# Gates of the feed-forwards and expert tiles: silu on ScalarE, or tanh with one more product on VectorE

### What does this kernel compute?

```python
# layer 0, mixer: gated feed-forward of width 1024
uv = y @ w_swiglu.T
u, g = jnp.split(uv, 2, axis=-1)
return x + u * jax.nn.silu(g) @ w_out.T
# layer 1, feed-forward: a shared one of width 352, and 8 experts of width 176, 2 for each token
g = jax.nn.silu(jnp.einsum('th,efh->tef', x, w_gate)) * jnp.einsum('th,efh->tef', x, w_up)
y = y + _swiglu_mlp(x, sw_gate, sw_up, sw_down).reshape(b, s, h)   # silu(x @ wg.T) * (x @ wu.T) @ wd.T
```

### What was edited?

The gate g is computed as g * (1 + tanh(g / 2)) / 2. ScalarE gives the tanh, a new VectorE instruction gives (tanh + 1) * g from the gate's bank, and the old product takes the factor 1/2 and the second scale. Counts of the product's semaphores double. The gate's bank is released by the new instruction, no longer by the activation. ORDER and BANKS have new strings for all engines.

```diff
@@ ORDER and BANKS: new strings
...
             if tile[0] == "H":
                 _, which, u, i, kind = tile
-                return (silu_ok if kind == "g" else h_ok), hidden_first[which, u] + i + 1
+                return h_ok, 2 * (hidden_first[which, u] + i) + (1 if kind == "g" else 2)
...
                 if kind == "gu":
-                    return hs_ok, m_tile[r, tile[3], tile[4]] + 1
+                    return hs_ok, 2 * m_tile[r, tile[3], tile[4]] + 2
...
@@ ScalarE, chain H
-                            act.activation(sg[0:m, n % SR, :], g[0:m, :], ACT.Silu, scale=IWS).then_inc(silu_ok, 1)
+                            act.activation(sg[0:m, n % SR, :], g[0:m, :], ACT.Tanh, scale=0.5 * IWS).then_inc(silu_ok, 1)
...
-                            act.wait_ge(h_ok, n + 1)
+                            act.wait_ge(h_ok, 2 * n + 2)
...
@@ ScalarE, chain M
-                            act.activation(hs[m_pair[r, p] % 2][:, a, :], m_bank(r, "gu", p, a)[:, 0:F1], ACT.Silu,
-                                           scale=IWS).then_inc(hs_silu, 1)
+                            act.activation(hs[m_pair[r, p] % 2][:, a, :], m_bank(r, "gu", p, a)[:, 0:F1], ACT.Tanh,
+                                           scale=0.5 * IWS).then_inc(hs_silu, 1)
...
@@ VectorE, chain H
                         dve.wait_ge(silu_ok, n + 1)
+                        dve.scalar_tensor_tensor(out=h, in0=h, scalar=1.0, in1=hidden_bank(which, u, i, "g")[0:m, :],
+                                                 op0=ALU.add, op1=ALU.mult).then_inc(h_ok, 1)
+                        yield
                         dve.wait_ge(hidden_in, hidden_full[which, u, i, "u"])
-                        dve.scalar_tensor_tensor(out=h, in0=hidden_bank(which, u, i, "u")[0:m, :], scalar=IWS,
+                        dve.wait_ge(h_ok, 2 * n + 1)
+                        dve.scalar_tensor_tensor(out=h, in0=hidden_bank(which, u, i, "u")[0:m, :], scalar=0.5 * IWS * IWS,
                                                  in1=h, op0=ALU.mult, op1=ALU.mult).then_inc(h_ok, 1)
...
@@ VectorE, chain M
                             v = hs[m_pair[r, p] % 2][:, a, :]
-                            dve.scalar_tensor_tensor(out=v, in0=m_bank(r, "gu", p, a)[:, F1:2 * F1], scalar=IWS, in1=v,
+                            dve.scalar_tensor_tensor(out=v, in0=v, scalar=1.0, in1=m_bank(r, "gu", p, a)[:, 0:F1],
+                                                     op0=ALU.add, op1=ALU.mult).then_inc(hs_ok, 1)
+                            dve.wait_ge(hs_ok, 2 * m_tile[r, p, a] + 1)
+                            dve.scalar_tensor_tensor(out=v, in0=m_bank(r, "gu", p, a)[:, F1:2 * F1], scalar=0.5 * IWS * IWS, in1=v,
                                                      op0=ALU.mult, op1=ALU.mult).then_inc(hs_ok, 1)
```

More of the change, by code:

```diff
@@ L138 @@
 ORDER = {
[L139 to L157, removed]
-            "MMMMMMMMMMMMMMMMMMMMMMMMMMMMMMMMMM"),
@@ L159 @@
[L159 to L178, removed]
-}
@@ L180 @@
[L180 to L187, removed]
+    "PE": ("AAAAAAAAAAAAAHHHAAHHAAAAAAHAHHAHHHHAHAAHHHHHHHHHHHHAAHHHAAAAAAAHKKHAHKKAHAAHHHHHHHHHHHHKHKHHKKAAHHAA"
+            "AAAAAHHAHHHHHALHAAHLHHLLLHHHLHHHLHHLHHLLKKHAHKKAHHAHHALAHKAKALAHAHHHLHKKAHLHHAHLAALHHLHLHHHRRHRHRRLL"
+            "RHAAHHHHRHHHRRHRAHKKAHKKHHHRKKHAHRAKKAHAAHHHRHAHRHHLHARAAHRRHHRHHHLLHHLLLLQAAHHAARRAAHHHHHHLLLHLHAAH"
+            "HKKHHHLKKHLHHAHKAKLHHKKHHLAHHALHRALHLHHLRRHHHHRRMRRHAAMHLLMMAAMRMMMAMHHHKKHLRKKRHHHKHKQRMMMHMHMMHHRK"
+            "KMRMAAMHHHMHRMMAAMHHRAMMHMLMLHMMHLHMAHAMMLAHRRRHLHMRMMLHHMMLHHMLHLLMHRRMMHMHHKKHHMHLMHKKHMHMLMMHKLKM"
+            "HMMHHLHKKMMHMMLHLHMMLHHMMHMLKKHMMHHMMHHKKMMLMLMRHLHHMHKHKMQMMHHMMKKMHHMHHMMHHMMMMHRRMHMMLLMRLMLRMMRM"
+            "MLMRLMMHMMHLLRRRMHRLMLMMKKMMMMMKKLLMRRLRMMRMLMMMMLRMMMMMMMMMMMMRRLLRKLKMMMMMMMMLLMRRLMRMMHHMMMMMQMHM"
+            "MMKKMMHMHMMMHMRRMMRRMRMRHMMHHMRRMMHRMMRMMMMMMMHHHHRMRMMMMMRMMMRMMMMMMRMMMMMHHMMMMRRRMMHMMMMHMMRRMMMR"
+            "MMMMMQHHHHMMMHHMMMHHMMMHMMMMMMMMMMMMMMMMMMMMMMMMMMMMMMMMMMMM"),
@@ new lines @@
+    "ACT": ("AAAWWWWWWWWWWWWWAAAAAAAWWWWAAAWWWWWWWWWWWWAAAWAAWAAAAAAAWWHHAAHAWAAWAAAHHAAAAHHHHAAAHAAHHHAHHAAAHAAA"
+            "HAAHHAAAAAAAAAAHHKKAKHHAAAAHHAHHAAAHKHAAAKHHKHAAHAAAAAAAAAAHHHHALHHAALAAHLLLLLLAHALALALHHHLHHLAAAHLL"
+            "HLLKLLKLLLALLLLLKALHLALHAHAALAHKAKAHLLKAAAHHLLHHLLALHHAAAAHAARAARHAAARRHHRRLLRRRRAHARHRHRHHRRHRRHRKK"
+            "RARRARARKRRRRAHKRKHHRARKRHAAHRRAAAHHRRHHRRAHRHAAAALHAAAHLALHAAALHLLHLLLLALAAAARRAALAHALHHLHHLLLLHLLL"
+            "LALALLLLLKLKLHLLHHHKLLAHKHKKLLHHHLLALHHAARAAHARRHHAAAAAARHMRRHRRRRRAAMLLMMRAAMAAMMMAMRHHKKRHRRRLRRKR"
+            "RHHKHKRMRMRRRRMRMRHMMRKRHRHMMAAMRRHHMMRMRAAAMHHMMMLMRLRHMMHLLRMAHHMAAMLLAAALLMHMAHAMALLLLLMMHLLAMHAL"
+            "LMLLHLLRLMMRLLLLLMLKKLHHLMHLMHHKHMMLLMMKKMHKMLLMHLLHMMLHMMHMMHHMMMKKHHMMMMHHMKMLMLMRLHHMKHKMHMMKHMMM"
+            "MHMMHMMMMRRHMMMLLMHHRRLMLLLMRRMRRMMLMLRRLMLMLLLMMRRRHRMLLRLLMLLRLLMLMRKRRMRMRMRKLLLLLRRLRRRKMMMRRLRR"
+            "LLMMLLMRRMMMLLRRMLLMMMMRRMMMMMRMLMMKKMMMMMMMMLLMRRMLMMHMRMMMMMHMKMMMMMHMMMMRRMMRRRRMHRMRRHRMHMRRMRMM"
+            "HMRMRRMMRRRRRMRRRRRMMMMRRRRHHMRHMMMMMRRMMMMMMRRMMMMHMRMMMRRMMMHMMMMMMMMMRRMMMMRMMMMHHMMMHMMMHHHMMMMM"
+            "MMMMMMMMMMMMMMMMMMMMMMMMMMMMMMMMMM"),
@@ new lines @@
+    "DVE": ("WAAAWWWWWWWWWWWWWWWWWWWWAWWAWWWWAAAAAWAAWAAWAAWAWWAWHAAHHHWWWHHHAHAHHAAAAAHAAHAAHAAHAHHAHHHAAHHHKKKK"
+            "KHKHKAAKKKAAAAAHAAHAAHAAHAHKHHHKHAHKKKKAAHHKHKKKHKKHAKHAHKHLAAAAALAAHAALAAHALHLLHLHLLHLHLLHLHLHKLALL"
+            "KKLAHHKKALKHLHLKLLHLHLKLLHLHLKHLLHLKLAKKHALHKHAAAAAKAAKAAKAALALLRLHHLRHKKLLRAHRHLARALRKRHRRHRHRRHRHR"
+            "HHKHKRRKKRHRHKKKKRHRHRHKHKRRHRKRKRRHRKRKHKHRRARHRARHAAAAALAAKAAHAAKAHLRLRLLHLRRHHRHKAQAARQLQRLHLRLRL"
+            "HLLHLHLLHLHLHKHKLLKLKLHHLKKLHLHLHKKLKLKLHLLALHKHALKLHLHLKLKHKHLKKAAHKRAAALAAKAAHAARALLRRRRLHLHHKHKLA"
+            "MLRAARMRMMRKLRMMMMLRRKKRHRHRHRHRKKLHLHKKLKKHRHRQMQQMMHMRHRKMRKRHRHRHRKKMKKMRKMRHRRKRMHMHKLMRHRAHMRAR"
+            "MMLLRMMRHKLHAAMLMAAALAALAAHAALAMLMHLRLRLRLRLMMLHRHHKHRRMKLLLRKMRHHKLLMLKHLHMHKHLMHLHKKLMKMKMMLHLLKLH"
+            "MLMLKLHLHLKLMMKKKHMHKHEHLKMMKKKHKHMEKKMELLLKLHMMHLLMKEEHEHEKKMMLMMLRRLRKKLHLHQMQMMHKHEEKEQMKRKMKKLMK"
+            "EEMMKKEHHHMMMEHRRHMHMLLMHHRRMLRLMLLRLMMRLMRLRMLRLRLRMMRLRLKKHLRKHMLKLKLMRKRMMRMEKEEKLERMMMRLRLRLMLEL"
+            "RLREMLRLMRREMLRMLELLELEREMMRRMMRLEERMMMRMLEMMRKKKLRRRLLMMLELREMMMRLLMRLLMRRELMELEMMREELRMRMMQEQEMEQK"
+            "MKRMMKEEKKMKEKHMHKMMMKEHLRRMHMRRHRMRHRRMRHRMRREMMRERMEMREHEMMRREEREHHEMMMMREREREMMRMMRERHRMMMRRMREMR"
+            "MMMRRHRMRMMMREHEEHMMEMREEERMRRERMEMMRMREHMRRMMMRRERMQMQQMMEEHHRMMEHHHMHHMEEMMEHMEHEMMMEMEEMMMMEEEEMM"
+            "MMEEMMMMMMMMEEMMMMEEEEEMMEMEEEEEEEEEEEEEEEEEEEE"),
@@ new lines @@
+    "POOL": ("AAAAAAAAAHAHAHAHHHHAAAAHAHAKAHAHHHAAHAAAHHKAAHAKHHHAAHHAAAHHLLLLHAHLAHLAHLLHKAAHLAAAHHKHHHRRARRHHRAH"
+            "KRARHRHAHAAAARHHQQQAQQQQQHHKHLLLLHLAHALHHLLKHHAAAALAHHKAHHHRRQQRRQQQQQHQQQQKRQHQQQRQAHARHRHHAARAHAKH"
+            "LLLLEEHEHHLLLHLKHEHKEEHLHEEEHHHQQQQQQKQQQEQQQQQQQHHHKEEEELLRRRLRLEELEERELRLREEERLEERLEEEEEQQQQQQQQKE"
+            "QQQQQQQQHHHEEEEEEEEERRRRHEREEERHREREEHEEERQQEQQQQQQHHEEEHEEEEEEEEEEEEEEEEEEEEEEEEEEE"),
+    "SP": ("AWZWWWWWWWWAWWWXWXWXWXXXAXXZZTAZZTAZZTAZTZZEAGGGDDZMTZZAMGGMGGMDDYZGGMDGDYZZGMDDYGGTMDDYGGMDDYGGMDDY"
+            "GDDYDMYGZTGMGGMDDYGGZZMDDGYGMDDYGGMDDYGGMDDYGGMDDYGGMEDDGYGZEMDEDGYGTMDDYGGMDDYGDDYZDMYGGMGGMDDYGGMD"
+            "DYGGMDDGEYGMDDGYGEEMDDGYGMDDYGGMDDGYGMDDYGGEMDDYGGDEDYGEDDYMDYMGGMGGMZDDGYGMDDYGGEMDDYGGMDDGYEGMEDDG"
+            "YGMDDGYGMDDYGGMDDGYGMDDYGGEZDDYGEDDYEDYMMGGMGGZMDDGYGMDDGEYGMDDGEYGMDDEGYGMDDYDDYDYEYEEEE"),
+}
@@ new lines @@
+BANKS = ("2345672345672345672563475634276543276543276543276543276543764523652436524236254736257436257364256745"
+         "6763762645372657432576435476476763753674524675324657346272537453763247653246537237546233534365276453"
+         "2674326574534526374357263457234657243657243657236472573623442476253476235467542364275346253746274652"
+         "7652736523627565546353453476342537642567325325637426357263475234562375623743435642364754363275267345"
+         "7267436572435724532473265436435473264573645732657326547325473524724325425746532746574734732736253625"
+         "3467253467253476253477655262563246372534634222565553543636362362362364526435264356243562436256256625"
+         "2752752742342362362536253762453745456562754346275727272735735352352342734276432765432765432765432765"
+         "243743765276543276543276543276543276543276543276")
@@ L943, in chain_m @@
                         for a in sides(r, p):
-                            pe.wait_ge(hs_ok, m_tile[r, p, a] + 1)
+                            pe.wait_ge(hs_ok, 2 * m_tile[r, p, a] + 2)
                             for b in range(2):
```

### What does the profiler show before the change?

The page is one execution under the profiler, slowest core; times in us unless marked ns, Lnnn a source line. Parts: engine busy times, 40 slices in busy tenths (PEclk is TensorE's granted clock), DMA queues, the critical chain, the costliest instruction groups (busy, mean ns, idle before and its releaser), DMA issues.

```text
span 1132.0 us, 18133 instructions
## 1 busy us (share of the span) xinstructions
PE 928.4 (82%) x6018; PEld 585.0 (52%) x6018; DVE 830.9 (73%) x2006; ACT 683.3 (60%) x1187; POOL 464.3 (41%) x436
## 2 busy tenths in 40 slices
PE   4097989789988969998999899997668887886650
PEld 2054555446554636664666567754247654664430
DVE  4846475787979868889989799777678878773533
ACT  5766575974894595488668636479543476333320
POOL 1334343244245624513762543622544266314423
PEclk9599999989999988998999899999779998998885
DMA  6567301010020311012633354664256776876863
GB/s 242 167 197 236 113 20 57 1 56 19 29 66 1 117 38 48 20 53 87 194 115 115 90 152 154 224 190 133 83 171 205 231 230 203 244 224 214 266 190 113
DMA packets 103126, 150.21 MB, mean 133 GB/s; under 512 B 8563, under 2 KB 75635, under 8 KB 103035
## 3 DMA queue, kind: packets, MB, share of 16 engines
q1 hardware_dynamic: 96891, 132.29, 37.8%
q0 software_dynamic: 6144, 16.79, 4.6%
HBM read 104.48 MB, written 44.56 MB: 132 GB/s over the span
## 4 chain that ended last, share of the span: by engine, by line
PE 54%; ACT 14%; DVE 13%; DMA 7%; issue 6%; POOL 4%; SPq 1%; POOLq 0%; DVEq 0%; ACTq 0%
PE bank L775 16%; PE bank L776 16%; PE bank L777 16%; DMA yg<-sorted_y,row 3%; DMA sorted_y<-ys 2%; PE bank L793 2%; DMA downw<-down_dram 2%; POOL sorted_x L1916 1%; PE bank L915 1%; PE bank L947 1%; ACT dt L1252 1%; DVE fin L1571 1%; PE bank L828 1%; DVE X L1759 1%; DVE kqv L1420 1%
## 5 line engine op out<-in xcount | busy, mean ns | idle before, releaser
L1867 POOL TENSOR_TENSOR hTl<-sg,hTh 128x512 f16<-128x512 f32 (+1 forms) x88 | 108.9, 1239 | 244.6 <-ACT hTh L1185 244.2
L775 PE MATMUL bank<-yTh,Wh 128*128 128x512 f16 x256 | 98.9, 386 | 35.1 <-POOL yTl L1859 28.5
L775 PE MATMUL bank<-xTh,Wh 128*128 128x512 f16 (+1 forms) x224 | 91.7, 409 | 38.9 <-ACT pj L1259 21.3
L775 PE MATMUL bank<-Wh,hTh 128*128 128x256 f16 (+1 forms) x352 | 98.2, 279 | 6.1 <-POOL hTl L1867 6.1
L1178 ACT ACTIVATE sg<-bank 128x512 f32<-128x512 f32 (+1 forms) x88 | 52.5, 596 | 79.5 <-PE bank L777 72.2
L776 PE MATMUL bank<-yTl,Wh 128*128 128x512 f16 x256 | 98.5, 385 | 0.0
L777 PE MATMUL bank<-yTh,Wl 128*128 128x512 f16 x256 | 98.5, 385 | 0.0
L776 PE MATMUL bank<-Wl,hTh 128*128 128x256 f16 (+1 forms) x352 | 97.9, 278 | 0.0
L777 PE MATMUL bank<-Wh,hTl 128*128 128x256 f16 (+1 forms) x352 | 97.8, 278 | 0.0
L1941 POOL DMA_INDIRECT yg<-sorted_y,row x64 | 69.3, 1082 | 59.1 <-DVE fin L1571 30.1
L1916 POOL DMA_INDIRECT sorted_x<-tok,row x64 | 70.6, 1104 | 54.1 <-DVE row L1515 37.7
(11 more groups left out here) (259 smaller groups left out, 2788.9 us busy)
## 6 DMA issues: line engine op xcount, KB each, us to landing
guw<-gu_dram SPq DMA_DIRECT2D x99, 352.0 KB, 3.9
downw<-down_dram SPq DMA_DIRECT2D x99, 176.0 KB
xs<-sorted_x SPq DMA_DIRECT2D x52, 256.0 KB, 3.4
sorted_y<-ys SPq DMA_DIRECT2D x47, 256.0 KB, 4.5
sorted_x<-ys SPq DMA_DIRECT2D x2, 3072.0 KB, 15.9
xa<-in_x_dram SPq DMA_DIRECT2D x8, 512.0 KB, 4.0
mix<-in_x_dram SPq DMA_DIRECT2D x16, 256.0 KB, 2.9
z_dram<-mix SPq DMA_DIRECT2D x16, 256.0 KB, 2.2
```

The lines of the kernel that those rows point to most:

```text
L775: pe.matmul(dst, lhs[0], rhs[0], start=first, stop=False, skip_group_check=True)
L1867: pool.tensor_tensor(hTl[0:m, n % HR, :], sg[0:m, n % SR, :], hTh[0:m, n % HR, :], ALU.subtract).then_inc(h_lo, 1)
```

### What were the times without the change?

| | |
|---|---|
| median of 3 runs | 1134.57 us (1134.26 to 1139.4) |
| the profiled execution's own time | 1134.26 us |
| its span in the profile | 1132.0 us |
| TensorE busy | 928.4 us (82%) |
| VectorE busy | 830.9 us (73%), 2006 instructions |
| ScalarE busy | 683.3 us (60%), 1187 instructions |
| GpSimd busy | 464.3 us (41%) |
| chain that ended last | TensorE 54%, ScalarE 14%, VectorE 13%, DMA 7% |

### Faster or slower?

The edit cost 1.9% of the run time.

The changed kernel takes 1156.89 us, the median of 4 runs (1151.65 to 1161.3), beside 1136.99 us (1134.26 to 1143.33) for the kernel before: ratio 1.0187, 95% interval 1.0142 to 1.0232. It is 20 us slower. The profiled execution took 1159.09 us, with a span of 1157.2 us.

The account below looks back on a forecast made before the run. The prediction took TensorE as the bound (busy 457 of 500 us from 200 to 700 us), VectorE close behind (424). Sum: 1134.6 - 20 for loads + 28 for products = 1142.6, about 1142 us, range 1118 to 1166.

Parts of the forecast that it names:

- Table loads go: ScalarE at both tiles' gates: 33 loads vanish, plus an estimated 12 returning to exp, 45 x 1.283 = 58 us.
- 20 us of them reach the end: Of 58 us of removed ScalarE loads, 20 shorten the kernel; the chain passes gate loads at 775 and 803 us.
- The products take 93 us of VectorE: One more product per hidden and expert tile, 93 us; VectorE busy 467 of 500 us from 200 to 700 us.
- This costs 28 us: VectorE work delays TensorE: 24 us (0.55 of 43) from 200 to 700 us, 4 us of the other 50 outside.
- The gate's bank is held longer: The gate's PSUM bank stays held until the new product reads it, where the activation freed it before; no size given.
- The other side: Products hide in VectorE's 76 us idle, delay 8 us, loads save 20: 1122 us; faster by over 0.5% had 0.35.

### Why was the prediction right on the side and too small?

The forecast was 1142 us, 7 us slower; measured were 20 us (1156.9 beside 1137.0 us, ratio 1.0187, interval 1.0142 to 1.0232).

**The main cause.** Most of the loss comes with the new order of all engines and its new plan of PSUM banks. With tanh alone in the old order the kernel took 1132.3 us. With tanh in the new order and bank plan, still without the new product, it took 1149.7 us: 17 us for the order and plan. With the product as well it takes 1156.9 us. That is 5 to 7 us for the product, depending on which of the measurements of the kernel before it is compared with, in an interval from 0 to 13 us. Put into the old order instead, without any rearrangement, the products cost 44 us (1176.5 us). So the new order is about 20 us better than the old one for work with the product, and about 17 us worse for work without it. The 20 us are rough, as the product put into the old order read its tile twice in place of the gate's bank and took 11 us more of VectorE. That the order was made so in order to place the products is the likely reading, not shown. A better order for the new arithmetic was not tried, and order and bank plan were never run apart, so which part of them makes the 17 us stays open.

**The sum had no term for this.** The forecast priced loads and products, and put the new order and bank plan at nothing. The runs give them 17 us.

**Table loads go: right, and somewhat fewer than forecast.** Forecast were 45 of 1.283 us; 38 went (97 to 59), and ScalarE's busy time fell from 683 to 635 us. The estimate missed that the convolution keeps its silu: with tanh alone in the old order its loads rose from 2 to 12, and in the changed kernel they are 7. The traces agree with the Trainium skill, "ScalarE: Activation LUTs", section "Table sets: the hidden batching unit", which lists tanh in the set of exp: in the changed kernel 5 loads are left at the 187 gates.

**20 us of them reach the end: wrong, and this is the step that failed.** Tanh alone in the old order, with 36 loads fewer, moved the time by 2 us (ratio 0.9972, interval 0.9944 to 1.0001). The 20 us were read off the chain that ended last, with two gate loads at 775 and 803 us. That chain held 7 of the 33 gate loads, 9.0 us; the rest of the 20 us had to come from loads at other functions. With tanh alone the same chain holds no gate load, but 7 loads of the convolution's silu, 8.4 us, where it had none before. So the chain won next to nothing. In an order that does not suit them loads do cost: in the new order silu in place of tanh, both without the product, took 1177.3 against 1149.7 us, for 65 loads more.

**The products take 93 us of VectorE: right.** They took 59.5 us at the hidden tiles and 32.9 at the expert tiles, 676 and 332 ns each. But VectorE's busy time grew by 70 us only (830.9 to 900.8). That it would be busy for 467 of the 500 us between 200 and 700 us was wrong: it is 430, since this stretch now holds less work of every engine (2858 matmuls for 3019). Here a loaded engine did not fill up further; the work moved to the right.

**This costs 28 us: near as a net figure by luck, not as a mechanism.** Between tanh alone in the old order and the changed kernel lie 24 us by the ratios (1.0187 - 0.9972, of 1135 us). But these are 17 us of order and bank plan, which the forecast did not have, and 5 to 7 us of product. With the 2 us for the loads in place of 20, the sum would have been 1134.6 - 2 + 28 = 1161 us. The split was off too. For all products outside 200 to 700 us, where VectorE looked idle, 4 us were allowed. Of the 99 expert tiles 74 stand behind 700 us, and the expert tiles' product cost 18 us in the old order, the hidden tiles' 26. A likely reason, not shown, is that the last third has idle time because its steps wait for each other, so that a longer step is felt there too.

**The gate's bank is held longer.** No run isolates it. It and the product together take the 5 to 7 us by which the changed kernel exceeds the same order without the product, unless the bank plan was itself shaped by it.

**The other side.** A time of 1122 us was forecast for the case that the new order hides the products and 20 us of loads are won. The new order did nearly hide them (5 to 7 us), but was not free, and the loads gave 2 us.

In the profiles, 14 of the 25 us between the spans are more idle time of TensorE (203.6 to 217.9 us) and 11 are longer busy time for the same 6018 matmuls. The mean granted clock over the span is 0.923 in both, so the clock's level does not explain the second part as far as this mean tells; what does is open.

### What carries over to other kernels?

Price freed time on an engine with room by what stands on the chain that ended last, and ask what takes its place there: 46 us off ScalarE gave 2 us here, since 9.0 us of gate loads on that chain gave way to 8.4 us of other loads. Where one function leaves a table, count the loads that the functions left behind will need. Work added to the second busiest engine cost 0.34 to 0.46 us for each us in an order that was not made for it. And where a change brings a new order with it, give the order a term of its own, and measure it without the change: here it held 15 of the 20 us.

### What did the runs show of the hardware?

`sg` is the gate's tile in SBUF. The new product of the hidden tiles was run in two forms. The one that reads `sg` twice, with no operand in PSUM, took 803 ns on average in the old order. The one that reads `sg` and a PSUM bank took 676 in the changed kernel. Here is first the one with a bank, then the one without (ns: minimum/median/longest):

```profile
L1438 DVE SCALAR_TENSOR_TENSOR sg<-sg,bank x88: 651/676/690, 62.9 to 1067.7; 128x512 f32<-128x512 f32 x80, 96x512 f32<-96x512 f32 x8
```

```profile
L1438 DVE SCALAR_TENSOR_TENSOR sg<-sg x88: 649/682/1749, 60.9 to 1073.5; 128x512 f32<-128x512 f32 x80, 96x512 f32<-96x512 f32 x8
```

Minimum and median are alike; only the longest grows, from 690 to 1749, so some of them were held up: 15 of the 88 took over 750 ns, and 14 of these began while a GpSimd instruction was running, as did 20 of the other 73. With a bank as operand 28 of the 88 began so, and none was held up. GpSimd's busy time rose too, from 463.3 us with tanh alone to 478.8. This agrees with the Trainium skill, "SBUF — State Buffer", section "SBUF: two separate sides", by which a VectorE instruction with two inputs in SBUF and a GpSimd instruction that reads SBUF lock each other out. It adds some 11 us of VectorE (88 x 127 ns) in the old order, which the rates of 0.34 to 0.46 us above include.
